# A causal mask moved from TensorE matmuls into a fused VectorE add, scale and minimum

### What does this kernel compute?

```python
Q = xn[:, None, :, :] * W_qk[None, :, None, :]
attn = jnp.einsum('bhse,bhte->bhst', Q, Q) / math.sqrt(eb)
causal = jnp.tril(jnp.ones((sb, sb), dtype=bool))
attn = jnp.where(causal[None, None], attn, -jnp.inf)
attn = jax.nn.softmax(attn, axis=-1)
Vv = xn[:, None, :, :] - avg_wte[None, None, None, :]
out = jnp.einsum('bhst,bhte->bhse', attn, Vv)
```

### What was edited?

TensorE no longer adds the mask with a matmul of an identity and a mask; the fifth score matmul closes the sum. VectorE runs one fused operation per half: it adds a mask tile in SBUF to the scores in PSUM, multiplies by -SC, writes the result back to the same place in PSUM, and reduces it to a minimum per row, which is the bias of the exponential. ScalarE's exponential uses a scale of -1. The two maxima, the scaling of them, their tile and their semaphore are gone; the reciprocals of head s-2 now come ahead of the fused operations, behind the same wait for the scores. The mask is a float tile of 98x196, zero in its first 98 columns and causal in the others.

```diff
                     for n, (lp, part, ab) in enumerate(terms):
-                        pe.matmul(o, Lh[:, lp, s], XT[:, at.par, part, ab, 0:cols], start=(n == 0), stop=False)
-                    mm = pe.matmul(o[:, cols - R:cols], idbf[:], maskbf[:], start=False, stop=True)
+                        mm = pe.matmul(o, Lh[:, lp, s], XT[:, at.par, part, ab, 0:cols], start=(n == 0), stop=(n == 4))
                 mm.then_inc(s_done, 1)
...
                             sc.activation(P[:, h % 4, cols], banks[0:R, h % 2, cols], ACT.Exp, bias=nm[:, h % 2, half:half + 1],
-                                          scale=SC, accum_out=sums[:, h % 4, half:half + 1]).then_inc(exp_done, 1)
+                                          scale=-1.0, accum_out=sums[:, h % 4, half:half + 1]).then_inc(exp_done, 1)
...
-            def softmax_max(at, h):
-                ve.wait_ge(s_done, heads(at, h))
+            def masked_max(at, h):
+
                 for half in (0, 1):
-                    ve.tensor_reduce(mx[:, h % 2, half:half + 1], banks[0:R, h % 2, R * half:R * half + R * (half + 1)],
-                                     AX.X, ALU.max).then_inc(max_done, 1)
+                    o = banks[0:R, h % 2, R * half:R * half + R * (half + 1)]
+                    top_of = ve.tensor_tensor_reduce(out=o, in0=o, in1=mask[:, R - R * half:TOK], scale=-SC, scalar=3e38,
+                                                     op0=ALU.add, op1=ALU.min, accum_out=nm[:, h % 2, half:half + 1])
+                top_of.then_inc(nm_ready, 1)
...
+                    a2, h_ = head_at(at, s - 2)
                     if soft:
-                        softmax_max(a, h)
-                    a2, h_ = head_at(at, s - 2)
+                        ve.wait_ge(s_done, heads(a, h))
                     if (main if s >= 2 else prev):
                         ve.wait_ge(exp_done, 2 * heads(a2, h_))
                         ve.reciprocal(rinv[:, h_ % 4, :], sums[:, h_ % 4, :]).then_inc(r_ready, 1)
                     if soft:
-                        ve.wait_ge(max_done, 2 * heads(a, h))
-                        ve.tensor_scalar(nm[:, h % 2, :], mx[:, h % 2, :], -SC, None, ALU.mult).then_inc(nm_ready, 1)
+                        masked_max(a, h)
...
-            own(po.memset(idbf[:], 0.0))
-            own(select(idbf[:], ALU.not_equal, 1.0, 0, 1, -1, R))
-            own(po.memset(maskbf[:], 0.0))
-            own(select(maskbf[:], ALU.is_ge, -1e30, 0, 1, -1, R))
+            own(po.memset(mask[:], 0.0))
+            own(select(mask[:, R:TOK], ALU.is_ge, -1e30, 0, 1, -1, R))
```

More of the change, by code:

```diff
@@ L93, in build @@
         id16 = sb("id16", [128, 128], F16)
-        idbf = sb("idbf", [R, R], BF16)
-        maskbf = sb("maskbf", [R, R], BF16)
+        mask = sb("mask", [R, TOK])
         before = sb("before", [R, R], F16)
@@ L139, in build @@
         P = sb("P", [R, 4, 3 * R])
-        mx = sb("mx", [R, 2, 2])
         nm = sb("nm", [R, 2, 2])
@@ L234, in build @@
         s_done = sem("s_done")
-        max_done = sem("max_done")
         nm_ready = sem("nm_ready")
```

### Where does the old version spend its time?

How to read it: one execution, slowest core, us unless ns; L and a number is a source line. 1 busy time by engine, 2 the same in 40 slices (tenths; PEclk the granted TensorE clock), 3 DMA queues, 4 the chain that set the end, 5 groups by cost and what they waited for, 6 DMA issues and landing times.

```text
span 4116.2 us, 115553 instructions
## 1 busy us (share of the span) xinstructions
PE 3636.9 (88%) x36404; PEld 3136.9 (76%) x36404; DVE 3002.1 (73%) x10160; ACT 2718.8 (66%) x8224; POOL 2299.7 (56%) x4065
## 2 busy tenths in 40 slices
PE   2399999899999999999989999999979999999995
PEld 1288888888888888888888888888956666666663
DVE  6788888788888878888888888888964444444432
ACT  1177777677777777777777777777745555555542
POOL 0045656555555655655655565555646666666664
PEclk9999999899999999999999999999989999999997
DMA  7861111111111111111111111112013333333334
GB/s 245 270 208 34 49 34 35 49 34 34 35 48 34 39 45 34 34 47 36 34 50 34 34 35 48 34 34 49 11 34 57 63 58 63 58 63 58 63 55 120
DMA packets 209031, 246.45 MB, mean 60 GB/s; under 512 B 37897, under 2 KB 188346, under 8 KB 204666
## 3 DMA queue, kind: packets, MB, share of 16 engines
q1 hardware_dynamic: 155258, 195.48, 16.7%
q0 software_dynamic: 53248, 43.84, 7.5%
HBM read 161.21 MB, written 87.61 MB: 60 GB/s over the span
## 4 chain that ended last, share of the span: by engine, by line
PE 36%; DVE 29%; issue 17%; POOL 9%; ACT 5%; SPq 1%; DMA 1%; DVEq 1%; POOLq 1%; ACTq 0%
PE banks L630 7%; POOL SUM L1352 7%; PE banks L585 6%; PE banks L567 4%; DVE mx L971 4%; PE banks L521 4%; DVE PT L992 3%; DVE L L981 3%; PE banks L725 3%; DVE L L984 3%; PE banks L594 3%; DVE OT L1152 2%; PE banks L614 2%; PE banks L607 2%; DVE wpart L935 2%
## 5 line engine op out<-in xcount | busy, mean ns | idle before, releaser
L1265 POOL TENSOR_SCALAR P<-P,rinv,nreg 98x98 f32<-98x98 f32 (+1 forms) x1536 | 871.0, 574 | 944.5 <-DVE rinv L1009 941.4
L1352 POOL DMA_INDIRECT SUM<-stream,desti x320 | 522.3, 1632 | 349.9 <-issue 335.1
L585 PE MATMUL banks<-XT,L 128*98 128x98 f16 (+1 forms) x7680 | 692.5, 234 | 1.4 <-DVE L L984 1.4
L832 ACT ACTIVATE P<-banks,nm 98x98 f32<-98x98 f32 (+1 forms) x1536 | 570.4, 378 | 165.1 <-DVE nm L1012 164.2
L630 PE MATMUL banks<-wo,OT 128*98 128x192 f16 x6912 | 652.1, 250 | 13.5 <-DVE OT L1155 9.5
L813 ACT ACTIVATE L<-xT,q 128x196 f16<-128x196 f32 x1536 | 617.4, 452 | 9.3
L630 PEld LDWEIGHTS banks<-wo,OT 128*98 128x98 f16 x6912 | 590.6, 126 | 24.6 <-DVE OT L1155 24.1
L521 PE MATMUL banks<-zT,w13t 128*128 128x490 f16 x2560 | 574.8, 372 | 19.2 <-DVE w2t L957 11.5
L585 PEld LDWEIGHTS banks<-XT,L 128*98 128x98 f16 x7680 | 576.9, 129 | 2.7 <-DVE L L984 2.3
L567 PE MATMUL banks<-wtok,X 96*98 96x192 f32 x2048 | 565.0, 385 | 0.7 <-DVE hbuf L1054 0.7
L1175 DVE TENSOR_TENSOR raw<-banks,raw 128x490 f32<-128x490 f32 x256 | 171.1, 668 | 480.9 <-ACT raw L873 475.7
(11 more groups left out here) (195 smaller groups left out, 7097.7 us busy)
## 6 DMA issues: line engine op xcount, KB each, us to landing
X<-x SPq DMA_DIRECT2D x384, 189.0 KB, 3.6
stream<-L_attn_wte SPq DMA_DIRECT2D x28, 1344.0 KB, 6.0
BUF<-empty SPq DMA_DIRECT2D x64, 375.2 KB
rows<-BUF SPq DMA_DIRECT2D x64, 375.2 KB
SUM<-hout SPq DMA_DIRECT2D x64, 147.0 KB
out<-SUM SPq DMA_DIRECT2D x8, 1176.0 KB, 17.7
r<-L_ffn_w SPq DMA_DIRECT2D x64, 96.0 KB
SUM<-stream,desti POOLq DMA_INDIRECT x320, 3.4
```

Of the source, the lines that this page charges most:

```text
L585: pe.matmul(o, Lh[:, lp, s], XT[:, at.par, part, ab, 0:cols], start=(n == 0), stop=False)
L832: sc.activation(P[:, h % 4, cols], banks[0:R, h % 2, cols], ACT.Exp, bias=nm[:, h % 2, half:half + 1], scale=SC, accum_out=sums[:, h % 4, ...
L1265: po.tensor_scalar(P[:, h % 4, cols], P[:, h % 4, cols], rinv[:, h % 4, half:half + 1], nreg[:, half:half + 1], ALU.mult, ALU.mult).then_i ...
L1352: po.indirect_dma_start(SUM, bass.IndirectOffsetOnAxis(ap=desti[:, pc, m, :], axis=0), yout[:, pc, m, :], None, bounds_check=N + CHUNK - 1 ...
```

### What were the times without the change?

| What | Before |
|---|---|
| Time, median of 3 runs | 4126.47 us (4112.99 to 4135.45) |
| The profiled execution, its span | 4116.2 us |
| TensorE matmul busy | 3636.9 us (88%) |
| TensorE weight load busy | 3136.9 us (76%) |
| VectorE busy | 3002.1 us (73%) |
| ScalarE busy | 2718.8 us (66%) |
| GpSimd busy | 2299.7 us (56%) |
| Granted TensorE clock, mean | 0.955 |
| Two maxima per head, line 971 | 1536 operations, 300 ns mean |
| Score matmuls, line 585 | 7680, 234 ns mean |

### Faster or slower?

Change in run time: -3.2%.

The kernel after takes 3988.91 us (median, 3981.69 to 3993.67), the kernel before, beside it, 4119.73 us (4110.69 to 4135.45): a ratio of 0.9679, 95% interval 0.9654 to 0.9704.

What follows compares the result with a forecast made beforehand. The prediction took a path crossing between TensorE (36% of the chain) and VectorE (29%) as the bound; about 40 us off for TensorE, VectorE some 20 us either way, gave 4085 us, 4025 to 4145 us in 8 of 10 cases.

Steps and rivals of the forecast that it cites:

- The direction: Whole kernel: faster by over 0.5% with chance 0.64, within 0.5% 0.22, slower by over 0.5% 0.14.
- The mask matmuls, two per head: TensorE, attention scores: 0.05 us each, 0.1 us a head, 77 us over 768 heads, of which about 40 us count.
- VectorE left about where it was: VectorE, attention: fused operations 0.17 and 0.27 us, reciprocal 0.1 us, replace 0.60 us; unchanged within 0.1 us a head.
- that the sum holds only the work that leaves: Attention part: gain mainly TensorE's mask matmuls, about 40 us; VectorE's exchanged work may add or take some 20 us.
- The slower side, a fused operation much dearer than a plain one: VectorE, attention: 0.3 us more per head loses about 105 us, less 40 won, near 4190 us; slower, chance 0.14.

### Why was the prediction wrong?

The main cause of the 131 us: TensorE's program became shorter ahead of its loop over pairs of images, and the loop so began at another place in memory. Before, TensorE stopped twice behind each jump back of that loop, and the profile names no event for which it waited; the second stop, of 2.1 us (28 times, 58.8 us), disappeared, and with it a part of TensorE's time at half clock. Moving the loop alone, with 40 instructions that repeat an early wait and with all work unchanged, took the kernel before from 4119.72 to 4022.17 us. Moving the loop of the kernel after back by 96 instructions brought the stop back at the same matmul and took it from 3988.91 to 4092.37 us. So some 98 to 103 us of the 131 are the place and not the work. The work itself was worth 27 us with the stop there on both sides (4119.72 to 4092.37) and 33 us without it (4022.17 to 3988.91), where 41 us were forecast. The direction came out as forecast, but three quarters of the gain came from something that the prediction did not have.

Point by point:

- **The mask matmuls, two per head: right.** The prediction took 0.05 us for each and counted a little over half of the heads, 40 us in all. The kernel before took 4022 us with its loop moved and 3972 us with the mask matmuls alone left out: both are free of the second stop, though their loops begin at different places, and 50 us lie between them. The kernel after took 4116 us with the mask matmuls put back and 4092 us with its loop moved back instead: both have the stop, and 24 us lie between them.
- **VectorE left about where it was: right.** The new operations were estimated at 0.17 and 0.27 us and hold 0.16 and 0.26 us of the chain. With the mask matmuls put back into the kernel after, so that VectorE's part stood alone, the time was 4116.25 us, a ratio to the kernel before of 0.9985 (0.9965 to 1.0004). The whole change comes out at 0.9679 (0.9654 to 0.9704), and the kernel before with the mask matmuls alone left out at 0.964 (0.9605 to 0.9674); the two intervals overlap, and this leaves no gain for VectorE's part there either.
- **The step that failed: that the sum holds only the work that leaves.** "So the gain is mainly TensorE's. 768 heads at 0.1 us are 77 us", of which 40 counted; the prediction priced TensorE's matmuls and passed over "issue 17%" in the chain that it quoted. In it lay the 58.8 us of second stops (1.4% of the span), in a row of TensorE's waits that names no event; the share alone does not tell them, for it was 19% after they had gone. Here the change to the length of TensorE's program took these stops away, whatever it did to the work. No term for it stood in the sum or in the range.
- **The slower side, a fused operation much dearer than a plain one: did not happen.** The two fused operations took 248 and 400 ns busy, with 141 ns each for reading out the minimum, of which all but 0.06 us overlapped on the chain.

The clock is the other part of the place's price. Windows of the kernel before at the beginning of one pass (us; busy time and count of each engine; granted clock; DMA share; GB/s):

```profile
1174.00:1177.00 3.00, 1.86 (x7) 1.12 (x8) 1.78 (x6) 1.14 (x5) 2.77 (x6) 0.53 0.68 170
1177.00:1180.00 3.00, 2.19 (x20) 2.08 (x20) 0.00 (x0) 0.19 (x1) 0.00 (x0) 0.50 0.88 216
1180.00:1183.00 3.00, 3.00 (x30) 2.92 (x29) 2.35 (x8) 1.30 (x5) 0.93 (x2) 0.83 0.30 67
```

and of the same kernel with its loop moved:

```profile
1138.00:1141.00 3.00, 2.45 (x14) 1.84 (x15) 2.21 (x7) 1.15 (x5) 2.95 (x7) 0.63 0.60 161
1141.00:1144.00 3.00, 3.00 (x31) 2.90 (x28) 1.18 (x4) 1.41 (x4) 0.35 (x1) 0.80 0.83 224
1144.00:1147.00 3.00, 3.00 (x37) 2.98 (x37) 2.85 (x18) 1.84 (x7) 1.24 (x2) 1.00 0.41 101
```

After two stops TensorE ran at 0.50, the 1.2 GHz level, into the third window; after one it was back at 1.00 (2.4 GHz) by then. Over the whole run the mean granted clock of 0.955 in 4116.2 us means about 370 us at half clock (2 x 0.045 x 4116.2), that of 0.970 in 4023.2 us about 241 us, 129 us less. Part of these 129 us lies in the stops themselves: over the 28 second stops of the kernel before the granted clock was 0.57 in the mean, so that about 50 of their 58.8 us were at half clock. That leaves some 79 us of work at half clock, worth about 39 us where TensorE holds the chain all the time. Stop and clock so come to about 98 us by this estimate, against 93.0 us between the two profiled executions and 97.5 us between the medians. No run measured the two apart.

What makes the stop is less sure than where it stands. That the profile names no event, that stops come behind each of the 28 jumps back and not in the first pass, which is entered without one, and that 8 instructions move the stop by 8, all point to TensorE waiting for its next piece of program right after the jump back, when the loop begins just ahead of the end of a piece. The Trainium skill (Advanced Engine Details and Errata, ISA Cache) gives cache lines of 16 KB, 256 instructions, which fits the size of the transfers in this case's page. It also gives TensorE 128 KB of such cache; no run here shows how much of the loop was held from pass to pass.

The transfers of the instruction queue bear the inference out in part. In four passes of each kernel one of them starts within 2 us behind the first transpose of a pass, whether or not the stop follows. In the kernel before one starts at 1084.7 us and takes 1.0 us, while TensorE stands from 1084.6 to 1087.2 us; in the kernel after one starts at 1126.6 us, and TensorE works on. Their number does not go with the stop: over 27 passes it is 10.0 per pass in the kernel before and 9.0 with its loop moved, but 9.2 and 9.0 in the kernel after with its loop moved back by 96 and by 88 instructions, where the stop is there, and 9.0 in the kernel after itself, where it is not. So the stop is not the price of one transfer more. It can be that of a transfer that is needed too soon, but what TensorE waited for does not stand in the trace, and this stays an inference.

Why VectorE's part gained nothing, though its busy time fell from 3002.1 to 2963.2 us, is shown in part: a stall moved. Before, the scaling of two numbers per row took 0.17 us as a rule and up to 0.82 us while GpSimd worked in SBUF. VectorE and GpSimd, timeline of the kernel before:

```profile
1516.10 1.00 POOL L1296 TENSOR_TENSOR V<-xn,avg 98x384 f32<-98x384 f32 x1
...
1516.31 0.81 DVE L1012 TENSOR_SCALAR nm<-mx 98x2 f32<-98x2 f32 x1
1517.03 0.41 DVE L981 SCALAR_TENSOR_TENSOR L<-xT,q,L 128x196 f16<-128x196 f32 x1
```

The scaling is gone, and in the kernel after the next operation, with both inputs in SBUF, meets the same GpSimd work and takes 0.84 us for its 0.42:

```profile
1500.93 1.00 POOL L1291 TENSOR_TENSOR V<-xn,avg 98x384 f32<-98x384 f32 x1
...
1501.31 0.84 DVE L979 SCALAR_TENSOR_TENSOR L<-xT,q,L 128x196 f16<-128x196 f32 x1
```

Over the attention part that operation went from 423 to 482 ns in the mean and the one behind it from 473 to 516 ns, against 225 ns that the scaling had taken. The Trainium skill (GPSIMD Engine Reference, Specifications) says that GpSimd's SBUF interfaces are shared with VectorE and names instructions with two SBUF inputs among those that contend; the 0.84 us of the operation with two inputs agrees. No run took GpSimd's work away to prove it, and what the moved stall cost in time was not measured.

### What carries over to other kernels?

Read the idle rows of the engine that holds the chain before pricing the work: a wait that names no event, once behind each jump back of a loop and inside an unbroken row of instructions, may belong to the place of the program in memory, and an edit ahead of the loop can start or end it, as it did here in both directions. To find out what a change of work is worth, hold the place of the loop fixed with instructions that do nothing, or vary it alone; here the work was worth 27 to 33 us and the place 98 to 103. And where two engines contend, an operation taken out may only hand its stall to the next one.

### What did the runs show of the hardware that was not expected?

- A loop that began 40 instructions further on ran 2.4% faster (4119.72 to 4022.17 us) with the same work: one stop of 2.1 us fewer behind each of 28 jumps back and a mean granted TensorE clock of 0.970 for 0.955.
- Moving the loop's start by 8 instructions moved the stop by 4 matmuls and their weight loads, and a loop of the same program moved back by 96 instructions ran 2.6% slower (3988.91 to 4092.37 us).
- A VectorE operation on two numbers per row took 0.81 us for 0.17 while a GpSimd operation of 1.00 us ran.
